# Second sweep of a graph kernel: one of three scaled one-hots becomes a copy on ScalarE and an add on GpSimd

## The chip, the core and the metric

One core of a Trainium2 chip runs the whole program. The metric is device microseconds of that core; each run gives one time, and the median of the runs is what is compared. Engines are called PE (TensorE), ACT (ScalarE), DVE (VectorE), POOL (GpSimd) and SP (SyncE, which only issues transfers).

## The reference, cut to what matters

Two graph layers with a residual and a layer norm after each. N = 1250 nodes with 512 features, E = 20000 edges (src, dst). The change lies in the second layer. There each node row is 128 scalar channels x0 and 128 vector channels of 3 components. For each edge e, w1..w4 are products of two small networks; the message is summed over the edges of a node:

```python
out0 = w1 * x0e * sh0[:, None] + w4 * (jnp.einsum('eum,em->eu', x1e, sh1) / jnp.sqrt(3.0))
out1 = w2[:, :, None] * x0e[:, :, None] * sh1[:, None, :] + w3[:, :, None] * x1e * sh0[:, None, None]
out = jax.ops.segment_sum(merge_irreps(out0, out1), edge_dst, num_segments=N)
```

What the change touches is the first term of `out1`: one vector of 128 numbers per edge, w2 * x0e, which goes into three directions m, each time with the edge's own scalar sh1[m].

## The kernel before, in words

**Stages.** A first stage sorts edges into tiles of 128 by block of 128 target nodes and scatters a 520-wide row of each into DRAM (`slots_d`). The first sweep does the attention layer, a node stage makes tables, the second sweep does the messages, and a last stage the output layer and norm.

**The second sweep** (lines 1167 to 1460) runs over NG = 83 groups of two tiles (k = 0, 1), 256 edges. 78 groups have both tiles in one block of nodes; the last MIX = 5 are "mixed", each tile with its own block. The helper `pipelined` (line 738) gives each engine a list of (lag, step): in turn i the engine runs, in the order of the list, each step for group i minus its lag. 14 turns are written out, then a hardware loop runs 8 turns per pass, and the end is written out again. So the order on each engine is fixed by its list, and engines meet only through semaphores. Most buffers are double (u = group mod 2) or fourfold (R = 4).

The lists before are, for one turn i:

- SP: `load` (the group's scalars `ed` and node positions `ilb`), then `load_factors` one group behind.
- POOL: `gather` (two indirect transfers of table rows, L1250), `one_hot` for group i-2 (two compares, L1271), `dots` for i-2 (two adds, L1258 and L1260, which wait for ACT's `dot_mul`).
- PE: `inner` (i-2, L1284), `sources` (i-1, L1328), `sums(0)` (i-4, tile 0), `hidden` (i-2, L1313 and L1316), `sums(1)` (i-4, tile 1), `factors` (i-2, L1340).
- ACT: `inner_out` (i-2, L1371), `node_part` (i-1, L1387), `dot_products` (i-2, six scaled copies, L1364), `log_part` (i-2: absolute, exponential, logarithm, L1377 to L1381), `scaled_rows` (i-3, six scaled copies of one-hots, L1353).
- DVE: `weights` (i-3, L1411), `messages` (i-3, L1419 to L1430, the last of which signals `msg_ready`), for mixed groups an extra add of sums, `products` (i-1, L1400), `softplus` (i-2, L1405), `turned_one_hot` (i, L1458), `accumulate` (i-4, L1437, waits for PE's `sum_ready`).

**The sums.** For a tile, `messages` leaves five blocks of 128 columns in `mm_sb`: one for out0, three for the second terms of out1 and, as a fifth, w2 * x0e. `sums` multiplies the first four with the plain one-hot of target rows (`oh`, 128 columns each), and the fifth with three one-hots scaled by sh1[m] (`ohs`, 384 columns), adding into the same PSUM bank `psA`. A float32 matmul shows as two passes in the trace. ACT makes the six scaled one-hots of a group (two tiles by three directions), and `oh_sh_ready` tells PE and others that they are there.

**Limits on reuse.** `gather` waits until the messages of group g-4 are done (four row buffers), and `dots` sits behind gather and one_hot on POOL. Counters named `issue`, `issue1`, ... are only incremented; no engine waits for them.

Of the kernel before, what the change touches and what calls it, by code (L numbers as in the profile page):

```python
# [8 lines left out]
ALU = mybir.AluOpType  # L9
# [43 lines left out]
def build(nc, x, src, dst, edge_rows, W, b, a, W_pre0, b_pre0, W_pre1, W_nd0, b_nd0, W_nd1, W_g1, b_g1,  # L53
          W_g2, b_g2, W_f1, W_f2, W_s1, W_s2, W_o0, b_o0, W_o1, out):
    ctx = ExitStack()
    with ctx:
# [174 lines left out]
        hf_used = sem("hf_used")  # L231
        fv_ready = sem("fv_ready")
        fa_ready = sem("fa_ready")
        issue_a = sem("issue_a")
        xs_turned = sem("xs_turned")
        xsT_ready = sem("xsT_ready")
        xw_ready = sem("xw_ready")
# [8 lines left out]
        with nc.Block() as block:  # L246
# [243 lines left out]
            def _(act):  # L490
# [7 lines left out]

                def hidden_in(b):
                    after(act, att_turned, b)  # L500
                    act.sem_inc(issue_a, 1)
                    act.activation(att.rearrange("p (c n) -> p c n", n=EA), er[:, b * NS:b * NS + NS, 0:EA], ACT.Copy).then_inc(att_ready, 1)

                def hidden_turned(b):
# [224 lines left out]
        a_done = sem("a_done")  # L729
        row_done = sem("row_done")  # L730
        acc_done = sem("acc_done")
        issue1 = sem("issue1")
        ft_turned = sem("ft_turned")
        ft_ready = sem("ft_ready")
        ft_out = [sem(f"ft_out{h}") for h in range(2)]
# [41 lines left out]
        with nc.Block() as block:  # L777
# [17 lines left out]
            @block.gpsimd  # L795
            def _(gp):
                def gather(g, c, n):

                    if not first(g, U):
                        gp.wait_ge(row_done, g - (U - 1))  # L800
                        gp.sem_inc(issue1, 1)
                    gp.wait_ge(ed_in[c], n * 16)
                    gp.sem_inc(issue1, 1)
                    for k in range(2):
                        gp.indirect_dma_start(xg[:, c, k, :], None, xt_d[:, :],  # L805
                                              bass.IndirectOffsetOnAxis(ap=ed[:, c, k, JD:JD + 1].bitcast(I32), axis=0))\
                          .then_inc(xg_in[c], 16)
                pipelined(gp, (0, gather), ring=U)
# [114 lines left out]
        rcp_ready = sem("rcp_ready")  # L923
        hb_ready = sem("hb_ready")
        stats_ready = sem("stats_ready")
        issue3 = sem("issue3")
        mv_ready = sem("mv_ready")
        sd_ready = sem("sd_ready")
        rstd_ready = sem("rstd_ready")
# [36 lines left out]
        with nc.Block() as block:  # L966
            @block.vector
            def _(v):
                def residual(q):

                    v.tensor_scalar(rcp[:, 0, :], acc[:, bass.ds(q * 2, 2), D], 1.0, None, ALU.mult).then_inc(rcp_ready, 1)
                    v.wait_ge(rcp_ready, q * 2 + 1)
                    v.reciprocal(rcp[:, 1, :], rcp[:, 0, :]).then_inc(rcp_ready, 1)
                    v.wait_ge(rcp_ready, q * 2 + 2)
                    after(v, x1_ready, q)
                    for k in range(2):
                        ins = v.scalar_tensor_tensor(hb[:, k, :], acc[:, bass.ds(q * 2 + k, 1), 0:D].rearrange("p b n -> p (b n)"),
                                                     rcp[:, 1, k:k + 1], xt[:, bass.ds(q * 2 + k, 1), :].rearrange("p b n -> p (b n)"),
                                                     ALU.mult, ALU.add)
                    ins.then_inc(hb_ready, 1)  # L980
                    v.wait_ge(hb_ready, q + 1)
                    v.sem_inc(issue3, 1)
                    for k in range(2):
                        ins = v.bn_stats(stats[:, k, :], hb[:, k, :])
                    ins.then_inc(stats_ready, 1)
                    v.wait_ge(stats_ready, q + 1)
                    v.sem_inc(issue3, 1)
                    for k in range(2):
                        ins = v.bn_aggr(mv[:, k, :], stats[:, k, :])
                    ins.then_inc(mv_ready, 1)  # L990
# [179 lines left out]
        ef = sb("ef", [P, R, 2, D], scope=sweep2)  # L1170
        hs = sb("hs", [P, 2, P], scope=sweep2)
        oh = sb("oh", [P, R, 2, P], scope=sweep2)
        ohs = sb("ohs", [P, 2, 2, SH - 1, P], scope=sweep2)
        ohT = sb("ohT", [P, 2, GE], F32R, scope=sweep2)
        P0c = sb("P0c", [P, 2, 2, 2 * HID], scope=sweep2)
        prod = sb("prod", [P, 2, 3 * MUL], scope=sweep2)
# [6 lines left out]
        ilb_in = [sem(f"ilb_in{c}") for c in range(U)]  # L1183
        ef_in = [sem(f"ef_in{r}") for r in range(R)]
        xj_in = [sem(f"xj_in{r}") for r in range(R)]
        issue2 = sem("issue2")
        oh_ready = sem("oh_ready")
        ohT_ready = sem("ohT_ready")
        oh_sh_ready = sem("oh_sh_ready")
        pi_ready = sem("pi_ready")  # L1190
        prod_ready = sem("prod_ready")
        ip_ready = sem("ip_ready")
# [25 lines left out]
        with nc.Block() as block:  # L1218
            @block.sync
            def _(sp):  # L1220
                def load(g, c, n):

                    if not first(g, U):
                        sp.wait_ge(oh_sh_ready, g - (U - 1))
                        sp.wait_ge(dot_mul, g - (U - 1))
                    sp.dma_start(ed[:, c, :, :], sd2[:, bass.ds(g * 2, 2), D:ROW]).then_inc(ed2[c], 16)
                    if not first(g, U):
                        sp.wait_ge(ohT_ready, g - (U - 1))
                    sp.dma_start(ilb[:, c, :].rearrange("p (k e) -> p k e", k=2), f_d[bass.ds(g * 2, 2), :].partition_broadcast(P)).then_inc(ilb_in[c], 16)

                def load_factors(g, c, n):

                    if not first(g, R):
                        sp.wait_ge(w_done, g - (R - 1))
                        sp.sem_inc(issue2, 1)
                    sp.dma_start(ef[:, c % R, :, :], sd2[:, bass.ds(g * 2, 2), 0:D]).then_inc(ef_in[c % R], 16)
                pipelined(sp, (0, load), (1, load_factors), ring=U)

            @block.gpsimd
            def _(gp):  # L1240
                def gather(g, c, n):
                    r = c % R

                    gp.wait_ge(ed2[c], n * 16)
                    gp.sem_inc(issue2, 1)
                    if not first(g, R):
                        gp.wait_ge(msg_ready, g - (R - 1))
                        gp.sem_inc(issue2, 1)
                    for k in range(2):
                        gp.indirect_dma_start(xj[:, r, k, :], None, tab_d[:, :],  # L1250
                                              bass.IndirectOffsetOnAxis(ap=ed[:, c, k, JD:JD + 1].bitcast(I32), axis=0))\
                          .then_inc(xj_in[r], 16)

                def dots(g, c, n):

                    r, u = c % R, c % 2
                    gp.wait_ge(dot_mul, g + 1)
                    gp.tensor_tensor(dot[:, u, :, 0, :], dot[:, u, :, 0, :], dot[:, u, :, 1, :], ALU.add).then_inc(dot_add, 1)  # L1258
                    gp.wait_ge(dot_add, g + 1)
                    gp.tensor_tensor(dot[:, u, :, 0, :], dot[:, u, :, 0, :], dot[:, u, :, 2, :], ALU.add).then_inc(dot_ready, 1)  # L1260

                def one_hot(g, c, n):

                    gp.wait_ge(ed2[c], n * 16)
                    if not first(g, R):
                        gp.wait_ge(sum_ready, upto(g - R))
                        gp.sem_inc(issue2, 1)
                        gp.wait_ge(oh_sh_ready, g - (R - 1))
                    gp.sem_inc(issue2, 1)
                    for k in range(2):  # L1270
                        ins = gp.tensor_scalar(oh[:, c % R, k, :], iota[:, :], ed[:, c, k, IL:IL + 1], None, ALU.is_equal)  # L1271
                    ins.then_inc(oh_ready, 1)
                pipelined(gp, (0, gather), (2, one_hot), (2, dots), ring=U)

            @block.tensor
            def _(pe):
# [11 lines left out]
                def sums(k):  # L1288
                    def step(g, c, n):
                        u = c % 2  # L1290
                        alone = mixed(g)
                        if k == 0:

                            pe.wait_ge(msg_ready, g + 1)
                            pe.wait_ge(oh_sh_ready, g + 1)
                        if alone or k == 0:
                            after(pe, acc2_done, upto(g - 1) + k)
                        for m in range(4):
                            pe.matmul(psA[:, P * m:P * m + P], mm_sb[:, u, k, P * m:P * m + P], oh[:, c % R, k, :],  # L1299
                                      start=((alone or k == 0) and m == 0), stop=False)  # L1300
                        mm = pe.matmul(psA[:, P:D], mm_sb[:, u, k, D:D + P], ohs[:, u, k, :, :].rearrange("p m n -> p (m n)"),  # L1301
                                       start=False, stop=(alone or k == 1))
                        if alone or k == 1:
                            mm.then_inc(sum_ready, 1)
# [40 lines left out]
            def _(act):  # L1345
                def scaled_rows(*which):
                    def step(g, c, n):
# [3 lines left out]
                        after(act, sum_ready, upto(g - 2))  # L1351
                        for k, m in which:
                            ins = act.activation(ohs[:, u, k, m - 1, :], oh[:, c % R, k, :], ACT.Copy, scale=ed[:, c, k, DIR + m - 1:DIR + m])  # L1353
                        if which[-1] == (1, 3):
                            ins.then_inc(oh_sh_ready, 1)
                    return step

                def dot_products(g, c, n):
                    r, u = c % R, c % 2
# [23 lines left out]
                def node_part(g, c, n):  # L1383
                    u = c % 2
                    after(act, hid_ready, g - 1)
                    for k, blk_r in enumerate(blocks(act, g)):
# [1 line left out]
                    ins.then_inc(p0c_ready, 1)  # L1388
                act.preload_act_table_set("natural_log_exp_and_others")
                pipelined(act, (2, inner_out), (1, node_part), (2, dot_products), (2, log_part),  # L1390
                          (3, scaled_rows((0, 1), (0, 2), (0, 3), (1, 1), (1, 2), (1, 3))), ring=U)

            @block.vector
            def _(v):
# [88 lines left out]
        with nc.Block() as block:  # L1483
            @block.vector
            def _(v):
# [8 lines left out]
                def add_layer(q):  # L1494
# [5 lines left out]
                        ins = v.tensor_tensor(rows, rows, psO[:, k, P:D].rearrange("p (m n) -> p n m", m=3), ALU.add)  # L1500
                    ins.then_inc(oh_done, 1)
                    v.wait_ge(oh_done, q + 1)
                    v.sem_inc(issue3, 1)
                    for k in range(2):
                        ins = v.bn_stats(stats[:, k, :], hb[:, k, :])  # L1505
                    ins.then_inc(ostats_ready, 1)
                    v.wait_ge(ostats_ready, q + 1)
                    v.sem_inc(issue3, 1)
                    for k in range(2):
                        ins = v.bn_aggr(mv[:, k, :], stats[:, k, :])  # L1510
                    ins.then_inc(omv_ready, 1)
# [64 lines left out]
```

## Time and profile before

| | |
|---|---|
| median of 3 runs | 1107.12 us (1106.97 to 1114.35) |
| the profiled execution | 1112.95 us, of which 1111.0 us span |
| PE busy | 935.7 us, 84% of the span |
| DVE busy | 840.2 us, 76% |
| POOL busy | 720.6 us, 65% |
| ACT busy | 626.7 us, 56% |
| granted PE clock, mean | 0.915 of full speed |

Read the span as stages: sorting to about 240 us, the first sweep to about 430 us, the node stage to about 540 us, the second sweep from about 545 to 1077 us, then the output stage. The second sweep is nearly half of the time. An engine's share over the whole span says little about it, since every stage has another limit; the rows below are therefore taken from that stage alone, and mostly from one of its repeating turns. A time in brackets behind an instruction is how long the engine stood idle ahead of it and what ended that.

### The profile page before, as it was taken

The numbers are of one execution on the slowest core, as the hardware profiler recorded it, in microseconds if no ns is written. First come the engines' busy times: TensorE is split into PE (matmuls) and PEld (weight loads), VectorE is DVE, ScalarE is ACT, GpSimd is POOL, SyncE is SP. The second block draws the span as 40 slices with busy tenths as digits, with TensorE's granted clock in tenths as the row PEclk, the third lists the DMA queues.
The fourth block names the chain that finished last, engine by engine and source line by source line (L and its number), as shares of the span: only waits on it lengthen the run. The fifth ranks groups of instructions, "written<-read, shape, count | busy, mean of one in ns | idle before, by whom it ended". The sixth has DMA issues, their size and how long they took to land. (4 is left out here: it accounts for less than half of the span.)

```text
span 1111.0 us, 23076 instructions
## 1 busy us (share of the span) xinstructions
PE 935.7 (84%) x5515; PEld 606.1 (55%) x5516; DVE 840.2 (76%) x2094; ACT 626.7 (56%) x1929; POOL 720.6 (65%) x859
## 2 busy tenths in 40 slices
PE   4676788609999999678389999999999999999963
PEld 1133333205555554368367777777777777777643
DVE  7875654307877777687179999999999999999857
ACT  2343534302333333256278888888888888888720
POOL 5777777757777777110267777777777777777600
PEclk9676888959999999889689999999999999999986
DMA  9645566647777777301588888888888888888402
GB/s 342 254 189 201 221 241 240 237 140 214 213 213 213 213 213 209 68 33 68 194 266 267 254 268 262 263 265 252 265 257 270 255 266 261 258 264 257 160 1 95
DMA packets 130320, 239.33 MB, mean 215 GB/s; under 512 B 58068, under 2 KB 70906, under 8 KB 130140
## 3 DMA queue, kind: packets, MB, share of 16 engines
q0 software_dynamic: 39840, 164.07, 45.0%
q1 hardware_dynamic: 90044, 74.39, 21.9%
q8 instruction: 21, 0.34, 0.1%
q10 hardware_dynamic: 384, 0.28, 0.1%
q14 instruction: 31, 0.25, 0.1%
HBM read 184.55 MB, written 54.12 MB: 215 GB/s over the span
## 5 line engine op out<-in xcount | busy, mean ns | idle before, releaser
L1250 POOL DMA_INDIRECT ring<-tab_d,ed x166 | 165.4, 996 | 68.8 <-DMA ed<-slots_d 25.5
L888 PE MATMUL ps<-ring,aw 128*128 128x512 f32 x332 | 187.6, 653 | 20.6 <-DVE aw L836 13.3
L805 POOL DMA_INDIRECT ring<-xt_d,ed x166 | 158.4, 954 | 59.6 <-issue 40.8
L1299 PE MATMUL ps<-oh,mm_sb 128*128 128x128 f32 x1328 | 186.2, 284 | 6.9 <-DVE acc L1437 6.9
L483 POOL DMA_INDIRECT slots_d<-stage,stage_pos x157 | 156.5, 997 | 47.8 <-issue 46.3
L1299 PEld LDWEIGHTS ps<-oh,mm_sb 128*128 128x128 f32 x1328 | 167.9, 193 | 24.3 <-issue 16.2
L1364 ACT ACTIVATE dot<-ring,ed 128x128 f32<-128x128 f32 x498 | 153.7, 387 | 0.1
L1353 ACT ACTIVATE ohs<-oh,ed 128x128 f32<-128x128 f32 x498 | 153.4, 386 | 0.5 <-PE ps L1301 0.5
L1301 PE MATMUL ps<-ohs,mm_sb 128*128 128x384 f32 x332 | 136.3, 492 | 0.0
L596 PE MATMUL ps<-wf,x 32*128 32x512 f32 x320 | 72.6, 830 | 48.5 <-ACT stage L525 33.2
L889 PEld LDWEIGHTS ps<-ring,aw 128*128 128x128 f32 x332 | 64.8, 195 | 82.6 <-issue 82.6
L1258 POOL TENSOR_TENSOR dot<-dot 128x256 f32<-128x256 f32 x83 | 60.6, 730 | 74.4 <-ACT dot L1364 74.4
L1411 DVE TENSOR_TENSOR ps<-ps,ef 128x1024 f32<-128x1024 f32 x83 | 102.3, 1232 | 0.8 <-PE ps L1340 0.8
L1271 POOL TENSOR_SCALAR oh<-iota,ed 128x128 f32<-128x128 f32 x166 | 99.9, 614 | 3.2
L848 DVE TENSOR_TENSOR acc<-acc,ps 128x513 f32 x88 | 60.7, 690 | 47.4 <-issue 33.1
L524 ACT ACTIVATE stage<-ps,ring 128x256 f32<-128x256 f32 x80 | 33.5, 470 | 102.8 <-DMA slots_d<-stage,stage_pos 68.6
L1400 DVE TENSOR_TENSOR prod<-ps,ring 128x768 f32<-128x768 f32 x83 | 78.6, 947 | 9.9 <-DMA ring<-tab_d,ed 7.2
L1284 PE MATMUL ps<-ident,prod 128*128 128x128 f32 x498 | 73.9, 286 | 6.4 <-DVE prod L1400 6.4
L1437 DVE TENSOR_TENSOR acc<-acc,ps 128x512 f32 x88 | 60.6, 689 | 24.7 <-PE ps L1301 23.3
L1425 DVE TENSOR_TENSOR mm_sb<-ps,ring 128x768 f32<-128x768 f32 x83 | 78.7, 948 | 0.0
L1284 PEld LDWEIGHTS ps<-ident,prod 128*128 128x128 f32 x498 | 53.8, 142 | 34.1 <-issue 27.2
L817 DVE SCALAR_TENSOR_TENSOR junk<-iota,ed,srow 128x128 f32<-128x128 f32 x166 | 51.8, 349 | 26.6 <-ACT srow L865 25.7
(234 smaller groups left out, 1762.0 us busy)
## 6 DMA issues: line engine op xcount, KB each, us to landing
ef<-slots_d SPq DMA_DIRECT2D x83, 512.0 KB
ilb<-f_d SPq DMA_DIRECT2D x83, 128.0 KB, 5.3
tab_d<-tabrow SPq DMA_DIRECT2D x5, 896.0 KB, 3.6
ed<-slots_d SPq DMA_DIRECT2D x166, 8.0 KB, 3.4
ring<-xt_d,ed POOLq DMA_INDIRECT x166, 3.8
ring<-tab_d,ed POOLq DMA_INDIRECT x166, 5.3
xt_d<-x SPq DMA_DIRECT2D x10, 257.0 KB, 3.4
out<-outrow SPq DMA_DIRECT2D x5, 512.0 KB, 2.8
```

The costliest lines, as they stand in the source:

```text
L483: g.indirect_dma_start(slots_d[:, :], bass.IndirectOffsetOnAxis(ap=stage_pos[:, q, k:k + 1], axis=0), stage[:, q, k, :], None).then_inc(sc ...
L805: gp.indirect_dma_start(xg[:, c, k, :], None, xt_d[:, :], bass.IndirectOffsetOnAxis(ap=ed[:, c, k, JD:JD + 1].bitcast(I32), axis=0))\
L888: pe.matmul(ps[:, 2 * u, :], aw[:, r, k, :], xg[:, c, k, 0:D], start=(alone or k == 0), stop=(alone or k == 1))
L1250: gp.indirect_dma_start(xj[:, r, k, :], None, tab_d[:, :], bass.IndirectOffsetOnAxis(ap=ed[:, c, k, JD:JD + 1].bitcast(I32), axis=0))\
L1271: ins = gp.tensor_scalar(oh[:, c % R, k, :], iota[:, :], ed[:, c, k, IL:IL + 1], None, ALU.is_equal)
L1284: mm = pe.matmul(psI[:, P * k:P * k + P], prod[:, k, P * m:P * m + P], ident[:, :], is_transpose=True, start=(m == 0), stop=(m == 2))
L1299: pe.matmul(psA[:, P * m:P * m + P], mm_sb[:, u, k, P * m:P * m + P], oh[:, c % R, k, :], start=((alone or k == 0) and m == 0), stop=False)
L1301: mm = pe.matmul(psA[:, P:D], mm_sb[:, u, k, D:D + P], ohs[:, u, k, :, :].rearrange("p m n -> p (m n)"), start=False, stop=(alone or k == 1))
L1353: ins = act.activation(ohs[:, u, k, m - 1, :], oh[:, c % R, k, :], ACT.Copy, scale=ed[:, c, k, DIR + m - 1:DIR + m])
L1364: ins = act.activation(dot[:, u, k, m, :], xj[:, r, k, P * (m + 1):P * (m + 2)], ACT.Copy, scale=ed[:, c, k, DIR + m:DIR + m + 1])
L1411: v.tensor_tensor(psS, psS, ef[:, c % R, :, :].rearrange("p k (h n) -> p (k h) n", h=2), ALU.mult).then_inc(w_done, 1)
L1425: v.tensor_tensor(mm_sb[:, u, :, P:D].rearrange("p k (m n) -> p k m n", m=3), wS[:, :, 0, 1, :].unsqueeze(2).to_broadcast([P, 2, 3, P]), x ...
```

## The change

`scaled_rows` makes two scaled one-hots per tile instead of three (four copies a group). A new ACT step `third_direction`, ahead of it in the list and also three groups behind, copies the fifth message block of both tiles with the scale sh1[2] into a new tile `third`. A new POOL step `add_third`, last in POOL's list and three groups behind, adds `third` to the fourth message block, which already holds the second term for that direction. `sums(0)` waits for that add besides what it waited for, and the wide matmul has 256 columns instead of 384. The counters `issue1`, `issue2`, `issue3` and `issue_a` become one, `issue`.

```diff
-        ohs = sb("ohs", [P, 2, 2, SH - 1, P], scope=sweep2)
+        ohs = sb("ohs", [P, 2, 2, SH - 2, P], scope=sweep2)
+        third = sb("third", [P, 2, P], scope=sweep2)
...
+                def add_third(g, c, n):
+
+                    u = c % 2
+                    gp.wait_ge(third_ready, g + 1)
+                    gp.tensor_tensor(mm_sb[:, u, :, 3 * P:D], mm_sb[:, u, :, 3 * P:D], third[:, :, :], ALU.add).then_inc(third_added, 1)
...
-                pipelined(gp, (0, gather), (2, one_hot), (2, dots), ring=U)
+                pipelined(gp, (0, gather), (2, one_hot), (2, dots), (3, add_third), ring=U)
...
                             pe.wait_ge(oh_sh_ready, g + 1)
+                            pe.wait_ge(third_added, g + 1)
...
-                        mm = pe.matmul(psA[:, P:D], mm_sb[:, u, k, D:D + P], ohs[:, u, k, :, :].rearrange("p m n -> p (m n)"),
+                        mm = pe.matmul(psA[:, P:3 * P], mm_sb[:, u, k, D:D + P], ohs[:, u, k, :, :].rearrange("p m n -> p (m n)"),
...
-                        if which[-1] == (1, 3):
+                        if which[-1] == (1, 2):
...
+                def third_direction(g, c, n):
+
+                    u = c % 2
+                    act.wait_ge(msg_ready, g + 1)
+                    after(act, third_added, g)
+                    for k in range(2):
+                        ins = act.activation(third[:, k, :], mm_sb[:, u, k, D:D + P], ACT.Copy, scale=ed[:, c, k, DIR + 2:DIR + 3])
+                    ins.then_inc(third_ready, 1)
...
-                          (3, scaled_rows((0, 1), (0, 2), (0, 3), (1, 1), (1, 2), (1, 3))), ring=U)
+                          (3, third_direction), (3, scaled_rows((0, 1), (0, 2), (1, 1), (1, 2))), ring=U)
```

## Rows read from the trace of the kernel before

**Rows 1.** Busy time by stretch: PE, PEld, DVE, ACT, POOL, PEclk, DMA share, GB/s

```profile
574.11:1033.72 459.61, 458.95 (x3497) 335.86 (x3496) 420.59 (x685) 391.26 (x1296) 352.47 (x455) 1.00 0.84 261
1050.00:1060.00 10.00, 7.87 (x64) 5.42 (x63) 8.17 (x15) 9.10 (x32) 4.07 (x6) 1.00 0.01 2
```

**Rows 2.** Timeline of POOL, one turn: start, us, engine, line, idle before

```profile
803.52 1.04 POOL L1250 DMA_INDIRECT ring<-tab_d,ed  x1 [0.16 <-issue]
804.86 0.95 POOL L1250 DMA_INDIRECT ring<-tab_d,ed  x1 [0.30 <-ACT ohs L1353]
805.85 1.21 POOL L1271 TENSOR_SCALAR oh<-iota,ed 128x128 f32<-128x128 f32 x2
807.80 0.73 POOL L1258 TENSOR_TENSOR dot<-dot 128x256 f32<-128x256 f32 x1 [0.74 <-ACT dot L1364]
808.61 0.73 POOL L1260 TENSOR_TENSOR dot<-dot 128x256 f32<-128x256 f32 x1
809.49 1.04 POOL L1250 DMA_INDIRECT ring<-tab_d,ed  x1 [0.15 <-issue]
```

**Rows 3.** Timeline of PE, ACT and DVE, the same turn

```profile
804.08 0.88 PE L1284 MATMUL ps<-ident,prod 128*128 128x128 f32 x6
805.00 0.38 ACT L1371 ACTIVATE ipT<-ps 128x256 f32<-128x256 f32 x1 [0.36 <-PE ps L1284]
805.87 1.85 ACT L1364 ACTIVATE dot<-ring,ed 128x128 f32<-128x128 f32 x6
807.36 0.41 DVE L1430 TENSOR_TENSOR mm_sb<-ps,mm_sb 128x256 f32<-128x256 f32 x1
807.71 1.16 PE L1299 MATMUL ps<-oh,mm_sb 128*128 128x128 f32 x8
807.83 0.28 ACT L1377 ACTIVATE lx<-ps 128x128 f32<-128x128 f32 x1
808.70 0.81 PE L1301 MATMUL ps<-ohs,mm_sb 128*128 128x384 f32 x2
808.91 0.29 DVE L1405 SCALAR_TENSOR_TENSOR hs<-ps,lx 128x128 f32<-128x128 f32 x1 [0.27 <-ACT lx L1381]
809.12 0.37 DVE L1458 TENSOR_SCALAR ohT<-ilb,pcol 128x256 fp32r<-128x256 f32 x1
809.45 0.71 PE L1340 MATMUL ps<-ws,hs 32*128 32x256 f32 x8
811.50 1.05 PE L1299 MATMUL ps<-oh,mm_sb 128*128 128x128 f32 x8
```

**Rows 4.** Timeline of a later turn, where PE does wait for DVE

```profile
1039.79 0.73 POOL L1260 TENSOR_TENSOR dot<-dot 128x256 f32<-128x256 f32 x1
1039.87 0.29 DVE L1405 SCALAR_TENSOR_TENSOR hs<-ps,lx 128x128 f32<-128x128 f32 x1 [0.95 <-ACT lx L1381]
1040.08 0.59 DVE L1458 TENSOR_SCALAR ohT<-ilb,pcol 128x256 fp32r<-128x256 f32 x1
1040.22 0.71 PE L1340 MATMUL ps<-ws,hs 32*128 32x256 f32 x8 [0.21 <-DVE hs L1405]
```

**Rows 5.** Durations of POOL's first add: count, ns min/median/max

```profile
L1258 POOL TENSOR_TENSOR dot<-dot x83: 717/730/737, 559.1 to 1057.7; 128x256 f32<-128x256 f32 x83
```

**Rows 6.** Timeline at the top of a loop pass, POOL and PE

```profile
676.82 1.04 POOL L1250 DMA_INDIRECT ring<-tab_d,ed  x1 [0.63 <-issue]
677.88 0.19 PEld L1328 LDWEIGHTS ps<-p1h,ohT 128*128 128x128 f32 x1 [0.31 <-issue]
```

**Rows 7.** The gathers' landing (L1250), and DVE's product in the following turn

```profile
DMA to landing us min/median/max: 3.8/5.3/7.4
...
813.70 0.95 DVE L1400 TENSOR_TENSOR prod<-ps,ring 128x768 f32<-128x768 f32 x1
```

**Rows 8.** Timeline of the last group: its message, and its first sums

```profile
1064.73 0.41 DVE L1430 TENSOR_TENSOR mm_sb<-ps,mm_sb 128x256 f32<-128x256 f32 x1
...
1069.79 2.05 PE L1299 MATMUL ps<-oh,mm_sb 128*128 128x128 f32 x8 [0.99 <-DVE acc L1437]
```

More of the change, by code:

```diff
@@ L233, in build @@
         fa_ready = sem("fa_ready")
-        issue_a = sem("issue_a")
         xs_turned = sem("xs_turned")
@@ L500, in hidden_in @@
                     after(act, att_turned, b)
-                    act.sem_inc(issue_a, 1)
+                    act.sem_inc(issue, 1)
                     act.activation(att.rearrange("p (c n) -> p c n", n=EA), er[:, b * NS:b * NS + NS, 0:EA], ACT.Copy).then_inc(att_ready, 1)
@@ L731, in build @@
         acc_done = sem("acc_done")
-        issue1 = sem("issue1")
         ft_turned = sem("ft_turned")
@@ L800, in gather @@
                         gp.wait_ge(row_done, g - (U - 1))
-                        gp.sem_inc(issue1, 1)
+                        gp.sem_inc(issue, 1)
                     gp.wait_ge(ed_in[c], n * 16)
-                    gp.sem_inc(issue1, 1)
+                    gp.sem_inc(issue, 1)
                     for k in range(2):
@@ L925, in build @@
         stats_ready = sem("stats_ready")
-        issue3 = sem("issue3")
         mv_ready = sem("mv_ready")
@@ L981, in residual @@
                     v.wait_ge(hb_ready, q + 1)
-                    v.sem_inc(issue3, 1)
+                    v.sem_inc(issue, 1)
                     for k in range(2):
@@ L986, in residual @@
                     v.wait_ge(stats_ready, q + 1)
-                    v.sem_inc(issue3, 1)
+                    v.sem_inc(issue, 1)
                     for k in range(2):
@@ L1185, in build @@
         xj_in = [sem(f"xj_in{r}") for r in range(R)]
-        issue2 = sem("issue2")
         oh_ready = sem("oh_ready")
@@ L1189, in build @@
         oh_sh_ready = sem("oh_sh_ready")
+        third_ready = sem("third_ready")
+        third_added = sem("third_added")
         pi_ready = sem("pi_ready")
@@ L1234, in load_factors @@
                         sp.wait_ge(w_done, g - (R - 1))
-                        sp.sem_inc(issue2, 1)
+                        sp.sem_inc(issue, 1)
                     sp.dma_start(ef[:, c % R, :, :], sd2[:, bass.ds(g * 2, 2), 0:D]).then_inc(ef_in[c % R], 16)
@@ L1244, in gather @@
                     gp.wait_ge(ed2[c], n * 16)
-                    gp.sem_inc(issue2, 1)
+                    gp.sem_inc(issue, 1)
                     if not first(g, R):
                         gp.wait_ge(msg_ready, g - (R - 1))
-                        gp.sem_inc(issue2, 1)
+                        gp.sem_inc(issue, 1)
                     for k in range(2):
@@ L1266, in one_hot @@
                         gp.wait_ge(sum_ready, upto(g - R))
-                        gp.sem_inc(issue2, 1)
+                        gp.sem_inc(issue, 1)
                         gp.wait_ge(oh_sh_ready, g - (R - 1))
-                    gp.sem_inc(issue2, 1)
+                    gp.sem_inc(issue, 1)
                     for k in range(2):
@@ L1502, in add_layer @@
                     v.wait_ge(oh_done, q + 1)
-                    v.sem_inc(issue3, 1)
+                    v.sem_inc(issue, 1)
                     for k in range(2):
@@ L1507, in add_layer @@
                     v.wait_ge(ostats_ready, q + 1)
-                    v.sem_inc(issue3, 1)
+                    v.sem_inc(issue, 1)
                     for k in range(2):
```

## The prediction

> **What bounds the kernel now.** I looked first at busy time by stretch, taken over the regular part of the second sweep alone. There PE is busy 458.95 of 459.61 us, while POOL works 352.47, DVE 420.59 and ACT 391.26 [rows 1]. A group has 46 matmul passes (6 inner, 4 sources, 20 sums, 8 hidden, 8 factors), so the 3497 passes are 76 groups of 6.05 us. Next I read the timeline of one turn, engine by engine. POOL's says where its time goes: the only wait worth the name is 0.74 us ahead of its first add, for ACT's six copies [rows 2]. PE's own turn shows no stall on another engine: the wide matmul starts at 808.70, and L1340 follows 0.75 us later with no wait [rows 3]. So PE, in order, sets the pace.
>
> But how far PE may speed up is set by the next loop, and I looked for it in the same rows. It runs PE inner, ACT copy, ACT dot copies, ACT logarithm, DVE softplus, PE factors, PE inner. From inner at 804.08 to the end of softplus (808.91 + 0.29 = 809.20) it takes 5.12 us [rows 3]. Where PE really waits for softplus, it starts 0.06 us after its end (1039.87 + 0.29 = 1040.16, then 1040.22) [rows 4]. So factors could have started at 809.26; it started at 809.45, with 0.19 us to spare. The PE loop can shrink by 0.19 us a group, to 5.86 (6.05 less 0.19), and no more, whatever the sums save.
>
> **The change, part by part.**
>
> *PE.* Eight 128-column passes take 0.99 us (807.71 to 808.70) and the two 384-column passes 0.75 [rows 3], either way about 0.124 us for 128 columns. The change drops 128 columns from each of two passes, for two tiles: 4 x 0.124 = 0.50 us a group. That is 38 us over 76 groups if nothing else bound, and 14 us (76 x 0.19) by the loop above.
>
> *ACT.* Two scaled copies become two other scaled copies, 128x128 float32, same kind as the six that take 1.85 us [rows 3], so 0.31 each: nothing net. ACT now waits for `msg_ready` ahead of the one-hot copies. The message of that turn ends at 807.77, ACT finishes the logarithm about 808.9 [rows 3], so the wait is hidden by 1.1 us. If it were not, the one-hot copies and the next `inner_out` behind it would be late. `third_added` of the group before is far older. The ring of `ed` and SP's loads wait on the same signals, which come at the same place.
>
> *POOL.* One add of 128x256 float32 is added: the nearest rows are the add of that shape, 717 to 737 ns over 83 cases [rows 5]. Its operands have other strides, so I bound it by 0.70 and 0.80 and take 0.73. What is the turn then? Without the wait it is: gather to gather 1.34, gather to compares 0.99, compares 1.21, add to add 0.81, add to next gather 0.88 [rows 2], together 5.23. The new add makes 5.96. Unknown are two joints the trace never shows without a wait: compares to first add and second add to third. POOL's joints lie between 0.04 (gather to compares) and 0.15 (add to gather); with a gain excluded because POOL is in order, the turn is 5.96 + 0.0 to 0.3. Both joints only test a semaphore, as the one at 0.04 does, so I take 0.07 for both: **6.03 us**. Each loop top costs POOL 0.63 instead of 0.15 [rows 6], 0.48 more, 8 times in 76 groups: 0.05 a group, mean 6.08.
>
> So POOL, which had a spare 0.74 us, gets 0.73 us of work plus a joint, and **becomes the bound just about where PE was**: 6.08 against 6.05 (PE's own loop tops, 0.31 [rows 6], are in that). That is +0.03 x 76 = +2.3 us.
>
> *What is late next.* PE waits at `sums(0)` for `third_added`; behind it in PE's order are hidden, sums of tile 1, factors and inner, so PE gives its saved time back there. How soon? The copies end at 807.72, POOL needs 0.81 + 0.73 + 0.04 + 0.73 = 2.3 us from there to the end of the new add, while the third direction's copies end at 808.9 + 0.62 = 809.5, which is 0.15 after POOL's second add could end (807.80 + 1.54) and so no wait once POOL runs a little later. So the add could be done by 810.3 at the earliest, PE's next sums begin at 811.50 [rows 3], after the change up to 0.25 earlier (sums of tile 1). At the new balance PE idles about 0.5 us at that point (6.08 less 5.55), so POOL may fall some 1.4 to 1.9 us behind its present place against PE. This head start is a gain, once: -1.5 us. Gathers start as much later. They land 5.3 us after issue, 7.4 at worst [rows 7]: the second one from 804.86 + 1.9 = 806.8 at 812.1, at worst 814.2; its user on DVE is at 813.70 [rows 7], so only the slowest would show, and `inner` stands over a microsecond behind. I cost it at nothing.
>
> *End of the sweep.* The last message ends at 1065.14; third copies, four one-hots (1.85 us together) and the add are done by 1067.1, PE's sums for it start only at 1069.79 [rows 8]. Nothing lost; 0.5 us of shorter sums perhaps gained. The merged counters are waited for by nobody: nothing.
>
> *PE's clock.* With about 0.5 of 6 us idle, could the granted clock fall? In a stretch of this sweep PE was busy only 7.87 of 10 us at a granted clock of 1.00, its 2.4 GHz level [rows 1], so I count nothing.
>
> Sum: +2.3 - 1.5 = +0.8, with half a microsecond either way: about +1 us. The profiled execution took 1112.95 us, so 1114 by its own measure; it lies 5.8 us above the median of the runs, 1107.12, and against that I forecast **1108 us**. What a measurement of this kernel can tell from no change is about 1%, 11 us.
>
> **Rivals.**
>
> 1. *POOL's turn is shorter than I read it* (some of the 0.30 between the gathers [rows 2] is not its own work). Then ACT's loop binds at 5.86: 76 x -0.19 = -14 us, **1093**. For it: reported spans on POOL are rough. Against it: starts, not spans, were added, and the 1.34 from gather to gather is stable. It counts as faster from a POOL turn under 5.88. Chance 0.14.
>
> 2. *Neither POOL nor ACT binds and PE gets all of it:* -38 us, **1069**. It needs both the POOL sum and the 0.19 us to be wrong. Chance 0.03.
>
> 3. *POOL and DVE get in each other's way, and the new bound pays.* In one place they already do: DVE's compare L1458 usually takes 0.37 us [rows 3], but 0.59 where it starts while a POOL add runs [rows 4]; there DVE is the one held back, and DVE has 0.5 us a group to spare (420.59 of 459.61 [rows 1]), so it costs nothing today. [...] With POOL 1.4 to 1.9 us later against DVE, L1458 (at 809.12) falls among its three adds. Price: if POOL stands back for half to all of L1458's 0.37 us once a group, the turn is 6.2 to 6.4, +13 to +28 us, middle +19, **1126**. It decides from 0.14 us a group, 11 us in all. 
> **How the numbers follow.** My forecast, POOL as the bound within 1% of the old pace, has 0.60; rivals 1, 2 and 3 have 0.14, 0.03 and 0.23. The joints' bounds (0 to 0.3) span -4 to +18 us by themselves, most of it near the low end, so the forecast's own range is 1100 to 1117. The range reaches down to rival 1 and up to the middle of rival 3: 1093 to 1126; outside lie rival 2, half of rival 1 and half of rival 3, about 0.2. Faster by over 1%: 0.17; within: 0.60; slower: 0.23.
>
> **What would show it.** Right: POOL's 0.74 us wait ahead of L1258 gone and its turn near 6.03 with no idle beyond its joints; PE idle about 0.5 us a group ahead of the sums of tile 0, released by POOL's new add; the wide matmul at 0.5 us for two passes; ACT never waiting for the message. Rival 1: POOL still waits somewhere, and PE waits for softplus ahead of L1340. Rival 3: gaps of 0.1 to 0.4 us ahead of POOL's adds while DVE's L1458 runs. Wrong altogether: the new add takes far from 0.73, or ACT's third-direction copies wait for the message so that POOL stands idle ahead of the new add.

## The result, and the profile after

The changed kernel took 1096.67 us in the median (1093.57 to 1100.01, four runs), beside 1108.74 for the kernel before: a ratio of 0.9881, 95% interval 0.9842 to 0.992. A second series on one chip gave 0.9889 (0.9857 to 0.992). It is faster by 1.2%, where I forecast no change: 1108 us, with 0.17 for "faster by over 1%". The time lies inside the range of 1093 to 1126.

First the regular part of the second sweep, counted as in [rows 1]. Columns of busy time by stretch: PE, PEld, DVE, ACT, POOL, PEclk, DMA share, GB/s; the kernel after:

```profile
572.10:1020.74 448.64, 440.91 (x3498) 333.05 (x3497) 436.98 (x685) 389.85 (x1295) 403.65 (x532) 1.00 0.84 267
```

The same 76 groups (3498 passes by 46) take 448.64 us instead of 459.61: 11.0 us less, 5.90 us a group instead of 6.05. The profiled spans differ by 12.7 us (1111.0 and 1098.3); the stretch also begins 2.0 us earlier, and what follows it is 0.3 us longer. So the gain is in the pace of the sweep. PE is no longer always busy (440.91 of 448.64, after 458.95 of 459.61), and POOL's busy time grew from 352.47 to 403.65 us, 51 us for 76 adds, 0.67 each.

POOL's timeline after, one turn (start, us, engine, line, idle before), which answers to [rows 2]:

```profile
804.51 0.95 POOL L1249 DMA_INDIRECT ring<-tab_d,ed  x1 [0.31 <-issue]
805.50 1.21 POOL L1276 TENSOR_SCALAR oh<-iota,ed 128x128 f32<-128x128 f32 x2
806.68 0.72 POOL L1257 TENSOR_TENSOR dot<-dot 128x256 f32<-128x256 f32 x1
807.47 0.73 POOL L1259 TENSOR_TENSOR dot<-dot 128x256 f32<-128x256 f32 x1
808.16 0.73 POOL L1265 TENSOR_TENSOR mm_sb<-mm_sb,third 128x256 f32<-128x256 f32 x1
809.05 1.04 POOL L1249 DMA_INDIRECT ring<-tab_d,ed  x1
810.40 0.95 POOL L1249 DMA_INDIRECT ring<-tab_d,ed  x1 [0.31 <-issue]
```

The 0.74 us wait of [rows 2] is gone, and POOL now waits for no other engine: from second gather to second gather the turn is 5.89 us (804.51 to 810.40). Add the starts up: gather to compares 0.99, compares to first add 1.18, adds 0.79 and 0.69, new add to gather 0.89, gather to gather 1.35. The compares are reported as 1.21 us long and the next add starts 1.18 after them; the second add as 0.73, and the third starts 0.69 after it. So in these two places, where neither instruction waits for the other's data, the next one starts 0.03 and 0.04 us before the reported end of the one ahead of it.

The other engines in that turn, the kernel after, beside [rows 3]:

```profile
806.34 0.60 PE L1307 MATMUL ps<-ohs,mm_sb 128*128 128x256 f32 x2
806.55 0.29 DVE L1420 SCALAR_TENSOR_TENSOR hs<-ps,lx 128x128 f32<-128x128 f32 x1
806.75 0.80 DVE L1473 TENSOR_SCALAR ohT<-ilb,pcol 128x256 fp32r<-128x256 f32 x1
806.89 0.71 PE L1346 MATMUL ps<-ws,hs 32*128 32x256 f32 x8
808.77 0.34 PE L1334 MATMUL ps<-p1l,ohT 128*128 x1
809.15 1.13 PE L1305 MATMUL ps<-oh,mm_sb 128*128 128x128 f32 x8
```

The wide matmul and what follows it are 0.55 us apart instead of 0.75. Ahead of the sums of tile 0 stands the stall: the last pass of `sources` starts at 808.77, the sums at 809.15, 0.38 later; in a turn of the kernel before the same distance is 0.17. They begin 0.26 us after the reported end of POOL's new add (808.16 + 0.73). A turn in which PE came long before, and is shown to wait, has the same distance; two lines of the kernel after:

```profile
879.88 0.73 POOL L1265 TENSOR_TENSOR mm_sb<-mm_sb,third 128x256 f32<-128x256 f32 x1
880.86 1.13 PE L1305 MATMUL ps<-oh,mm_sb 128*128 128x128 f32 x8 [1.13 <-POOL mm_sb L1265]
```

There, too, the sums start 0.25 us after the add's end. So PE waits for POOL in six of every eight turns, though these short waits are not named in the list of waits; in the other two, just behind the top of a loop pass, PE comes later by itself. DVE's L1473 now takes 0.80 us, where it took 0.37 in [rows 3].

At the top of a loop pass POOL loses nothing now. Two first gathers of the kernel after, eight turns apart:

```profile
679.55 1.04 POOL L1249 DMA_INDIRECT ring<-tab_d,ed  x1
...
726.63 1.04 POOL L1249 DMA_INDIRECT ring<-tab_d,ed  x1 [0.15 <-issue]
```

47.08 us for eight turns is 8 x 5.885 with no extra, where the kernel before showed 0.63 us of idle instead of 0.15 [rows 6].

### The profile page after: what moved, and what is told of

Same layout as the page of the kernel before. It is cut to its first block and busy times, and to the rows that moved or that the text cites. A ratio compares the mean times of both kernels' runs of the same rounds, so it can differ in the third digit from the quotient of the medians.

```text
span 1098.3 us, 23315 instructions
## 1 busy us (share of the span) xinstructions
PE 913.5 (83%) x5515; PEld 603.7 (55%) x5516; DVE 855.9 (78%) x2094; ACT 625.9 (57%) x1929; POOL 775.3 (71%) x942
## 5 line engine op out<-in xcount | busy, mean ns | idle before, releaser
L1305 PE MATMUL ps<-oh,mm_sb 128*128 128x128 f32 x1328 | 189.3, 286 | 10.8 <-DVE acc L1452 7.9
L1305 PEld LDWEIGHTS ps<-oh,mm_sb 128*128 128x128 f32 x1328 | 163.9, 193 | 41.2 <-issue 32.0
L1359 ACT ACTIVATE ohs<-oh,ed 128x128 f32<-128x128 f32 x332 | 104.9, 386 | 0.0
L1307 PE MATMUL ps<-ohs,mm_sb 128*128 128x256 f32 x332 | 100.3, 384 | 0.0
L1334 PE MATMUL ps<-p1h,ohT 128*128 x166 | 64.7, 390 | 8.2 <-DVE ohT L1473 5.9
L595 PEld LDWEIGHTS ps<-wf,x 32*128 32x128 f32 x320 | 22.1, 220 | 86.9 <-issue 59.7
```

Source lines behind the costliest of these rows:

```text
L595: mm = pe.matmul(psQ[:, k, :], hfT[rows, b % 2, EP * q:EP * q + EP], wf2[rows, :].rearrange("h (a b n) -> h b a n", a=2, b=2), start=True, ...
L1307: mm = pe.matmul(psA[:, P:3 * P], mm_sb[:, u, k, D:D + P], ohs[:, u, k, :, :].rearrange("p m n -> p (m n)"), start=False, stop=(alone or k ...
```

## The experiments

Three theories. **A**: POOL's turn of 5.89 us is the bound of the changed kernel; the other engines could go faster. **B**: the loop through ACT's logarithm has its floor at 5.86, as I had recorded, and POOL only happens to be full. **C**: DVE, whose L1473 is held by POOL's adds, is the bound.

**1. The narrow matmul alone.**

```diff
-mm = pe.matmul(psA[:, P:D], ..., ohs[:, u, k, :, :]...)
+mm = pe.matmul(psA[:, P:3 * P], ..., ohs[:, u, k, 0:2, :]...)
```

> The kernel before with only the wide matmul cut from 384 to 256 columns; ACT still makes six scaled one-hots and the first term of the third direction is left out of the sums. It shows what PE gains when POOL gets no new work. Theory A (in the changed kernel POOL's turn of 5.89 us is the bound, and the rest could go at PE's own 5.61 as it did after hiccups): a mean of 5.65 us a group with loop tops, against 6.05, 76 x 0.40 = 30 us faster than before, ratio 0.973. Theory B (my recorded floor, the loop through ACT's logarithm at 5.86): 14 us faster, ratio 0.987. Theory C (DVE, held by POOL's adds, is the bound of the changed kernel): as A here, since no third add holds DVE.

Measured: 1083.34 us, ratio 0.9758 (0.9734 to 0.9783), about 27 us faster than before, where A expected 30. B is out: the pace is 5.61 us a turn between loop tops, 0.25 below my floor. The rows of this kernel show why, beside [rows 3]:

```profile
801.88 1.85 ACT L1364 ACTIVATE dot<-ring,ed 128x128 f32<-128x128 f32 x6
802.39 0.60 PE L1301 MATMUL ps<-ohs,mm_sb 128*128 128x256 f32 x2
802.91 0.44 PE L1313 MATMUL ps<-ipT,ws1c 128*64 128x128 f32 x4
803.18 0.39 PE L1316 MATMUL ps<-ohT,P0c 128*64 128x128 f32 x4
803.63 0.26 ACT L1377 ACTIVATE lx<-ps 128x128 f32<-128x128 f32 x1
803.81 0.73 POOL L1258 TENSOR_TENSOR dot<-dot 128x256 f32<-128x256 f32 x1 [0.38 <-ACT dot L1364]
804.50 0.60 PE L1301 MATMUL ps<-ohs,mm_sb 128*128 128x256 f32 x2
804.70 0.29 DVE L1405 SCALAR_TENSOR_TENSOR hs<-ps,lx 128x128 f32<-128x128 f32 x1
805.05 0.71 PE L1340 MATMUL ps<-ws,hs 32*128 32x256 f32 x8
```

ACT's logarithm begins 1.75 us after the start of the six copies, where it was 1.96 (805.87 to 807.83 [rows 3]). Those 0.21 us were no work of ACT: it waited for PE's `hidden` (L1316), which comes after the sums of tile 0 and so moves up when they get shorter. I had counted a wait for PE as part of the loop that limits PE. The loop itself has not gone: factors start 0.06 us after the end of softplus (804.99, then 805.05), the distance of a wait [rows 4], and they do so in every turn of this kernel, where the kernel before had 0.24. So at 5.61 the loop closes. It costs PE little: the wide matmul is 0.52 us from its successor for tile 0 (802.39 to 802.91) and 0.55 ahead of factors. POOL waits again for ACT here (0.38).

**2. The changed kernel without POOL's add.**

```diff
-pipelined(gp, (0, gather), (2, one_hot), (2, dots), (3, add_third), ring=U)
+pipelined(gp, (0, gather), (2, one_hot), (2, dots), ring=U)
-pe.wait_ge(third_added, g + 1)
+pe.wait_ge(third_ready, g + 1)
```

> The changed kernel without the add on POOL; ACT still makes the copies, PE waits for them, and they go nowhere (the first term of the third direction is left out). Theory A: POOL's turn falls to about 5.2 and PE sets the pace at 5.61, 30 us faster than before, ratio 0.973. Theory B: no change against the changed kernel, ratio 0.987 to before. Theory C: DVE's L1473 is still held by the two other adds, so between the two, 0.975 to 0.988.

Measured: 1081.39 us, ratio 0.9754 (0.9725 to 0.9784). A's 0.973 lies in that interval, and B's 0.987 does not; C's range of 0.975 to 0.988 is touched at its edge, so C is left to run 7. The copies on ACT, their wait for the message and a wait of PE for these copies are all in it and cost nothing that can be seen against run 1; the POOL add, with PE's wait for it, takes back some 15 us. Its timeline has POOL's wait back, and DVE's compare still longer than 0.37:

```profile
800.46 0.73 POOL L1257 TENSOR_TENSOR dot<-dot 128x256 f32<-128x256 f32 x1 [0.38 <-ACT dot L1379]
801.56 0.58 DVE L1473 TENSOR_SCALAR ohT<-ilb,pcol 128x256 fp32r<-128x256 f32 x1
```

**3. The changed kernel with one more POOL add.** ACT's next copies wait for it.

```diff
+gp.tensor_tensor(spare[:, :, :], iota[:, :].unsqueeze(1).to_broadcast([P, 2, P]), third[:, :, :], ALU.add).then_inc(spare_done, 1)
```

> The changed kernel with one more add of the same shape on POOL behind the new one, into a tile that nobody reads. Theory A: every us of it shows. At the pitch of 0.69 us that the new add has behind the second one: 83 x 0.69 = 57 us, less what fill and tail hide, so 50 to 57 us slower than the changed kernel, ratio to before 1.034 to 1.04. With the joint that I had recorded (0.73 + 0.035): 58 to 64 us. Theories B and C: POOL must first become the bound, but since it was full this is the same minus at most 2 us; the run is there for the size of the joint.

Measured: 1155.47 us, ratio 1.0405 (1.0378 to 1.0431), some 59 us above the changed kernel. The pace is 6.69 us, 0.80 more than before the extra add. Every us put on POOL shows, as A says; but the size is 0.80, not 0.69, and the 59 us lie outside the 50 to 57 expected, in the range that I gave for the joint of the prediction. That is no support for that joint, as one turn of this kernel shows:

```profile
804.71 1.21 POOL L1279 TENSOR_SCALAR oh<-iota,ed 128x128 f32<-128x128 f32 x2
805.26 0.86 DVE L1476 TENSOR_SCALAR ohT<-ilb,pcol 128x256 fp32r<-128x256 f32 x1
805.89 0.82 POOL L1259 TENSOR_TENSOR dot<-dot 128x256 f32<-128x256 f32 x1
806.79 0.74 POOL L1261 TENSOR_TENSOR dot<-dot 128x256 f32<-128x256 f32 x1
807.48 0.73 POOL L1267 TENSOR_TENSOR mm_sb<-mm_sb,third 128x256 f32<-128x256 f32 x1
808.16 0.74 POOL L1268 TENSOR_TENSOR spare<-iota,third 128x256 f32<-128x256 f32 x1
```

Two adds without a common wait are again 0.69 and 0.68 apart, so the joint is what the changed kernel showed. The remaining 0.11 is in the first add, 0.90 to the next instead of 0.79. In this kernel DVE's compare comes while POOL's own compares run; it ends at 806.12, and its undisturbed 0.34 us would put its work at 805.78 to 806.12, over the start of that add. That POOL was held there, for 0.1 us, is read from these lines and was not tested by itself.

**4. The wide matmul kept.** ACT and POOL as changed, PE with 384 columns, the third of them zeros.

```diff
-ohs = sb("ohs", [P, 2, 2, SH - 2, P], scope=sweep2)
+ohs = sb("ohs", [P, 2, 2, SH - 1, P], scope=sweep2)
-mm = pe.matmul(psA[:, P:3 * P], ...
+mm = pe.matmul(psA[:, P:D], ...
```

> The changed kernel with the matmul left at 384 columns, the third scaled one-hot being zeros: PE does its old work while ACT and POOL do their new work. Theory A: PE's 6.01 us again binds, POOL's turn of 5.89 fits in it with 0.1 us idle: 0 to +3 us against before, ratio 0.999 to 1.003. My recorded sum (POOL 6.08 with loop tops) says +1 us. If the new copies or the wait for the add cost something by themselves it is slower than 1.005.

Measured: 1108.5 us, ratio 0.9989 (0.9969 to 1.001). PE's turn is 6.01 again, and all of POOL's new work fits beside it, as A says. So the new steps cost nothing by themselves. The run does not size the joint, since my recorded 6.08 for POOL would have given +1 us here, and it does not decide between A and C.

**5. The merged counters alone.** The kernel before with `issue1`, `issue2`, `issue3` and `issue_a` made one.

> The kernel before with only the counters merged into one, nothing else of the change. Nobody waits for them: no difference, ratio 0.997 to 1.003. If part of the change's 1.2% came from here, ratio below 0.995.

Measured: 1107.46 us, ratio 1.0 (0.9979 to 1.0022). Nothing came from there.

**6. DVE's compare in steps of two columns.**

```diff
-v.tensor_scalar(ohT[:, u, :], ilb[:, c, :], ...
+v.tensor_scalar(ohT[:, u, :].rearrange("p (a b) -> p b a", b=2), ilb[:, c, :].rearrange("p (a b) -> p b a", b=2), ...
```

 Theory A (POOL's turn sets the pace): DVE gets 0.3 us of idle a turn, the pace stays 5.89, ratio to before 0.985 to 0.991. Theory C (DVE, held by POOL, is the bound): pace towards 5.61, ratio 0.974 to 0.98.

Measured: 1097.23 us, ratio 0.9897 (0.9866 to 0.9928). The time is what A expects, but the edit missed its purpose, as the line of that kernel (count, ns min/median/max) shows:

```profile
L1473 DVE TENSOR_SCALAR ohT<-ilb,pcol x83: 344/806/822, 547.6 to 1034.7; 128x256 fp32r<-128x256 f32 x83
```

The shortest case is still 0.34 us, so the steps did not slow it, and it is held as before. This run decides nothing between A and C.

**7. Less work on DVE instead.** The last instruction of the messages on two columns only.

```diff
-v.tensor_tensor(mm_sb[:, u, :, 0:P], wS[:, :, 1, 1, :], mm_sb[:, u, :, 0:P], ALU.add)
+v.tensor_tensor(mm_sb[:, u, :, 0:2], wS[:, :, 1, 1, 0:2], mm_sb[:, u, :, 0:2], ALU.add)
```

> The changed kernel with DVE's last instruction of the messages (L1445, 0.41 us) cut to two columns, about 0.1 us, so most of the w4 term is left out. DVE, which shows no idle time in the changed kernel since POOL's adds hold its L1473, gets 0.3 us a turn; POOL's work stays. Theory A (POOL's turn is the bound): the pace stays 5.89, ratio to before 0.985 to 0.991. Theory C (DVE as held by POOL is the bound): 0.28 us a turn less, towards PE's 5.61, ratio 0.972 to 0.978.

Measured: 1096.49 us, ratio 0.9906 (0.9869 to 0.9943); no faster than the changed kernel in the same series (1095.05). From the timeline of this kernel:

```profile
800.38 0.15 DVE L1445 TENSOR_TENSOR mm_sb<-ps,mm_sb 128x4 f32<-128x4 f32 x1
800.66 1.21 POOL L1276 TENSOR_SCALAR oh<-iota,ed 128x128 f32<-128x128 f32 x2
801.70 0.29 DVE L1420 SCALAR_TENSOR_TENSOR hs<-ps,lx 128x128 f32<-128x128 f32 x1 [0.30 <-ACT lx L1396]
806.29 0.15 DVE L1445 TENSOR_TENSOR mm_sb<-ps,mm_sb 128x4 f32<-128x4 f32 x1
806.56 0.63 POOL L1276 TENSOR_SCALAR oh<-iota,ed 128x128 f32<-128x128 f32 x1
```

DVE got its 0.3 us and spends them waiting for ACT; the turn stays 5.9 us (800.66 to 806.56; the view ends inside the last line). C is out for the changed kernel.

**8. A compare moved from POOL to DVE** (one_hot of tile 1 as a DVE step, with its own semaphore for ACT).

```diff
-for k in range(2):
-    ins = gp.tensor_scalar(oh[:, c % R, k, :], iota[:, :], ed[:, c, k, IL:IL + 1], None, ALU.is_equal)
+gp.tensor_scalar(oh[:, c % R, 0, :], iota[:, :], ed[:, c, 0, IL:IL + 1], None, ALU.is_equal).then_inc(oh_ready, 1)
...
+v.tensor_scalar(oh[:, c % R, 1, :], iota[:, :], ed[:, c, 1, IL:IL + 1], None, ALU.is_equal).then_inc(oh1_ready, 1)
```

> The changed kernel with the one-hot compare of tile 1 moved from POOL to DVE. POOL's turn falls by 0.61 to about 5.28. Theory A: POOL no longer binds; DVE's turn of 5.55 without being held grows by 0.2 to 0.3 and by up to 0.4 where POOL holds it: 5.75 to 5.95 us, ratio to before 0.978 to 0.993. If DVE were not held at all, 5.75: 0.98.

Measured: 1104.14 us, ratio 0.9974 (0.994 to 1.0009), slower than the changed kernel, and just outside the 0.978 to 0.993 that I expected. Its timeline:

```profile
803.83 0.73 POOL L1258 TENSOR_TENSOR dot<-dot 128x256 f32<-128x256 f32 x1 [0.46 <-ACT dot L1379]
805.36 0.88 POOL L1266 TENSOR_TENSOR mm_sb<-mm_sb,third 128x256 f32<-128x256 f32 x1
805.45 0.71 PE L1345 MATMUL ps<-ws,hs 32*128 32x256 f32 x8 [0.33 <-DVE hs L1420]
805.57 0.75 DVE L1474 TENSOR_SCALAR oh<-iota,ed 128x128 f32<-128x128 f32 x1
```

Here POOL waits (0.46), PE waits for DVE (0.33), and DVE's instructions follow each other without idle time: DVE has become the bound, at 5.98 us. The moved compare takes 0.75 us beside POOL's add, where its shortest case is 0.27, and the add beside it 0.88 instead of 0.73. So taking work from POOL does not help if it goes to the engine that POOL's adds hold.

**9. The third direction shared out, a faster version.** In odd groups tile 1 keeps the wide matmul; copy and add do tile 0 alone.

```diff
+t = slice(0, 2 - u)
+gp.tensor_tensor(mm_sb[:, u, t, 3 * P:D], mm_sb[:, u, t, 3 * P:D], third[:, t, :], ALU.add).then_inc(third_added, 1)
...
+n3 = 3 if u == 1 and k == 1 else 2
+mm = pe.matmul(psA[:, P:P + n3 * P], mm_sb[:, u, k, D:D + P], ohs[:, u, k, 0:n3, :].rearrange("p m n -> p (m n)"),
```

> The changed kernel with the work shared out: in odd groups the third direction of tile 1 goes back to the wide matmul (five scaled one-hots, 384 columns for that tile), and the copy and the add do tile 0 alone. Theory A: POOL's turn averages 5.89 - 0.15 = 5.74, PE's 5.61 + 0.1 = 5.71, and buffers of two groups and more let them average: 5.74 a group, 0.3 below the 6.05 of before, 23 us faster than before, ratio 0.979, and faster than the changed kernel by 11 us. If turns don't average (each turn goes at its slower engine): even turns 5.89, odd ones 5.8, ratio 0.985.

Measured: 1088.36 us, ratio 0.9835 (0.9794 to 0.9877). As that interval overlaps the changed kernel's, both ran again side by side.

> The changed kernel unaltered, beside the next run on the same chip: ratio to before 0.985 to 0.991.

> The kernel with the shared-out third direction once more, beside the changed kernel on the same chip: from its mean pace of 5.75 us with loop tops against 5.92 for the changed one, 76 x 0.17 = 13 us faster than the changed kernel; ratio to before 0.975 to 0.983.

Measured: the changed kernel 1095.05 us, 0.9889 (0.9857 to 0.992); the shared version 1085.62 us, 0.9797 (0.9771 to 0.9824). It is faster than the kernel before, and than the changed kernel by 9 us; the expected 13 was somewhat high. Lines of its first run:

```profile
806.09 0.47 POOL L1266 TENSOR_TENSOR mm_sb<-mm_sb,third 128x128 f32<-128x128 f32 x1
810.16 0.81 PE L1309 MATMUL ps<-ohs,mm_sb 128*128 128x384 f32 x2
811.72 0.73 POOL L1266 TENSOR_TENSOR mm_sb<-mm_sb,third 128x256 f32<-128x256 f32 x1
```

POOL's turns go 5.89 and 5.62 in alternation; PE's go 5.61 and 5.79 to 5.87, with 6.16 at a loop top. An undisturbed pass of eight turns takes either engine some 46.05 us, 5.76 a turn, where the changed kernel takes 47.08: the longer turns of one engine are averaged with shorter ones. POOL's turns leave no room for a wait, as the short add saves 0.26 to 0.27 us and 5.89 less that is 5.62. So POOL still sets the pace by these rows, with PE hardly faster.

## Why the prediction was wrong

*What bounds the kernel before.* Right: PE. With the narrow matmul alone the turn falls from 6.01 to 5.61.

*PE's term.* 0.50 us a group was somewhat high. Where nothing waits, the wide matmul and its successor came 0.21 to 0.22 us closer for a tile (from 0.74 in the kernel before to 0.52 in run 1, tile 0), so PE saved some 0.43; the pace fell by 0.40, as the loop then held factors for the 0.03. PE's wait for POOL in the changed kernel is then 0.28 us a turn (5.89 less 5.61), where 0.5 was forecast.

*The next floor, 5.86.* Right in kind, wrong in size, though it did not decide the time: the loop closes at 5.61. It contained 0.21 us in which ACT waited for the engine that the loop was to limit. What exposes such a wait is the start of L1377: 807.83 [rows 3] is 0.11 after the end of the copies (807.72). And the 0.19 was taken from 6.05, a mean with the loop tops in it, where the turn is 6.01, from inner at 804.08 [rows 3] to the next one in the kernel before:

```profile
810.09 0.88 PE L1284 MATMUL ps<-ident,prod 128*128 128x128 f32 x6
```

6.01 less 0.19 less 0.21 is 5.61, the pace of run 1.

*POOL's term, the step that failed.* The mechanism was right: POOL's wait of 0.74 is filled, POOL becomes the bound, PE idles ahead of the sums of tile 0, released by the new add. The add is 0.73 us as taken. The joints were mis-sized: I took +0.07 us for two, and excluded a gain "because POOL is in order". Measured from start to start they are -0.03 (compares to add: 1.18 against 1.21) and -0.04 (add to add: 0.69 against 0.73). With a hundredth or two at the other joints the turn is 5.885 instead of 6.03, 0.145 x 76 = 11 us, of the 13 us between +2.3 and the measured -11.0. I added starts where the trace had them, and a reported span where I saw none, and the span ran past the next start. For the first joint the trace of the kernel before did have the starts, so "never shows without a wait" was wrong. Behind a gap of 2.04 us POOL runs a turn there without the wait for ACT:

```profile
885.31 0.95 POOL L1250 DMA_INDIRECT ring<-tab_d,ed  x1 [2.04 <-issue]
886.30 1.21 POOL L1271 TENSOR_SCALAR oh<-iota,ed 128x128 f32<-128x128 f32 x2
887.48 0.72 POOL L1258 TENSOR_TENSOR dot<-dot 128x256 f32<-128x256 f32 x1
890.50 0.95 POOL L1250 DMA_INDIRECT ring<-tab_d,ed  x1 [0.31 <-issue]
```

The compares and the first add are 1.18 apart, and the whole turn is 5.19 (885.31 to 890.50) instead of 5.23. With an add of 0.73 that is 5.92, with one of 0.69 it is 5.88: a gain of about 10 to 13 us over 76 groups, and the gain could have been forecast.

*The loop tops.* Also wrong: 0.05 us a group taken, none measured, 4 us over the sweep. With the 11 of the joints that is 15, more than the 13 missed; the rest is that the mean of the regular part is 5.90 and not 5.885, mostly by one gap ahead of a gather at 876.19 us. The 0.48 us was seen where POOL also waited in every turn; where it never waits, the loop top is not seen. Which part of it POOL hides was not tested.

*The head start.* -1.5 us was taken. With POOL at 5.885 the regular part should be 76 x (5.885 - 6.047) = 12.3 us shorter, and it was 11.0 shorter: no gain of this kind is seen.

*The terms costed at nothing.* ACT's copies and waits, the merged counters: confirmed by runs 2, 4 and 5. The gathers: in the kernel after, DVE's product waited for one in two turns between 600 and 1000 us, 2.5 us together. POOL's passes of eight turns kept to 47.1 us all the same, but for the one with the gap at 876.19.

*The rivals.* The time is close to rival 1's (1093), but by another mechanism. Its condition, a POOL turn shorter than read, is met to within 0.005 us, at 5.885 against its bound of 5.88, though not for its reason: the idle 0.31 between the gathers is still there where POOL waits for nothing, and the compares were in the sum as a span, not by starts. Of its two signs one is there: factors start 0.05 us after softplus's end (806.84, then 806.89), in every turn. But POOL waits for no one, so its own turn sets the pace, and the loop, which closes at 5.61, only follows. Rival 3's contention exists: DVE's L1473 went from 0.37 to 0.80 us, and in runs 3 and 8 a POOL add was longer by 0.10 and 0.15 us where a DVE compare ran: a longer span, not the gap ahead of the add that the prediction named as the sign. In the changed kernel itself POOL's adds are not longer (0.72, 0.73 and 0.73 us in the median), and run 7 shows that DVE's loss costs nothing there. By the Trainium skill (SBUF — State Buffer, "Who interferes with whom") a VectorE instruction in a two-port mode and a GpSimd instruction exclude each other, and whichever issues first keeps the shared ports, so either may lose; these lines agree, with DVE as the usual loser.

## What to carry to other kernels

When work moves to an engine that has just enough idle time for it, the forecast is a difference of two nearly equal turns, and hundredths of a microsecond a turn decide it: take the new turn from start-to-start distances of neighbours that do not wait on each other, not from reported spans, and bound joints on both sides. Look for the rare turn in which the wait is absent, as behind a gap: it shows the engine's own turn before anything is changed. Before a loop is called a floor, strike every wait out of it, above all a wait for the engine whose floor it is to be. And where two engines end up close, sharing the moved work between them by alternating groups can give more than moving all of it.

## What the hardware showed that I had not expected

In the changed kernel POOL's adds of 128x256 start 0.69 us apart where the second depends on nothing of the first, and 0.79 to 0.81 where it waits for the first. A DVE compare of 0.34 us took 0.80 us beside POOL's adds, also with its columns in steps of two (run 6), and 0.86 in run 3. PE starts 0.25 us after the reported end of a POOL add on which it waits, and 0.06 us after the end of a DVE instruction [rows 4].
